# Own tiles and pieces of x and u written over 128 partitions instead of four quarters of 32

**Profile.** How to read it: one execution, slowest core, us unless ns; L and a number is a source line. 1 busy time by engine, 2 the same in 40 slices (tenths; PEclk the granted TensorE clock), 3 DMA queues, 4 the chain that set the end, 5 groups by cost and what they waited for, 6 DMA issues and landing times.

```text
span 415.0 us, 3779 instructions; the slowest of 8 cores (402.5 to 415.0 us)
## 1 busy us (share of the span) xinstructions
PE 240.2 (58%) x1304; PEld 115.0 (28%) x1304; DVE 184.9 (45%) x383; ACT 78.1 (19%) x138; POOL 131.0 (32%) x156
## 2 busy tenths in 40 slices
PE   0071286326926665953955292795965966757951
PEld 0020031003403211511521150352433533524520
DVE  0220621363331473346054336569577293349124
ACT  3042243223220632230153322030000000000000
POOL 4000046150251146222025422117537067342001
PEclk9998558665965958785796596595695989575955
DMA  8999999999999999999999999999999559965000
GB/s 179 213 219 214 222 220 257 267 266 258 263 265 253 263 265 265 265 269 264 267 264 265 271 261 278 336 354 317 336 337 268 219 145 292 336 206 156 0 0 25
DMA packets 29738, 99.81 MB, mean 241 GB/s; under 512 B 4562, under 2 KB 4818, under 8 KB 29202
## 3 DMA queue, kind: packets, MB, share of 16 engines
q0 software_dynamic: 15936, 57.02, 47.5%
q1 hardware_dynamic: 13778, 42.49, 41.9%
HBM read 99.24 MB, written 0.26 MB: 240 GB/s over the span
## 4 chain that ended last, share of the span: by engine, by line
DMA 51%; PE 13%; DVE 10%; issue 8%; another core or an unknown queue 8%; SPq 6%; POOL 2%; POOLq 0%; ACT 0%; DVEq 0%
DMA gathered_rows<-adj_part,list_of_quarters 47%; PE acc_groups L392 11%; DVE turned_rows L587 5%; DMA own_chunks<-adj_own 5%; SPq L328 4%; SPq L341 2%; PE acc_own L379 1%; POOL powered L916 1%; POOL gathered_rows L882 1%; PE end_z L423 0%; DVE in_tile L645 0%; DVE squares_and_eps L725 0%; POOLq L163 0%; DVE rsum L717 0%
## 5 line engine op out<-in xcount | busy, mean ns | idle before, releaser
L587 DVE STREAM_TRANSPOSE turned_rows<-gathered_rows 128x1024 f32<-128x1024 f32 x96 | 115.5, 1229 | 130.3 <-DMA gathered_rows<-adj_part,list_of_quarters 114.6
L882 POOL DMA_INDIRECT gathered_rows<-adj_part,list_of_quarters x96 | 91.8, 956 | 226.6 <-DVE turned_rows L587 129.8
L392 PE MATMUL acc_groups<-turned_rows,rhs_layer 128*64 128x256 f32 x768 | 114.4, 463 | 47.8 <-DVE turned_rows L587 42.3
L379 PE MATMUL acc_own<-own_chunks,rhs_layer 128*64 128x512 f32 x256 | 77.9, 736 | 46.1 <-DVE rhs_layer L576 23.5
L392 PEld LDWEIGHTS acc_groups<-turned_rows,rhs_layer 128*64 128x64 f32 x768 | 67.7, 169 | 99.0 <-DVE turned_rows L587 51.9
L528 ACT ACTIVATE x_own<-own_chunks 128x1024 bf16<-128x1024 f32 x64 | 67.6, 1056 | 145.2 <-DMA own_chunks<-adj_own 142.0
L379 PEld LDWEIGHTS acc_own<-own_chunks,rhs_layer 128*64 128x64 f32 x256 | 19.0, 161 | 77.5 <-issue 49.6
L535 ACT ACTIVATE acc_sb<-acc_groups 128x256 f32<-128x256 f32 x6 | 2.3, 383 | 169.3 <-PE acc_groups L392 130.8
L410 PE MATMUL small<-in_list,in_tile 128*128 128x112 bf16 (+4 forms) x64 | 6.2, 230 | 43.1 <-DVE in_list L650 43.1
L449 PE MATMUL acc_layer<-adj_late,hd_listed 128*64 128x512 f32 x48 | 19.6, 938 | 16.6 <-DVE hd_listed L752 16.6
L916 POOL TENSOR_TENSOR powered<-to_power,minus_half 128x4 f32<-128x4 f32 (+1 forms) x8 | 10.0, 1248 | 33.2 <-DVE to_power L727 33.1
(11 more groups left out here) (100 smaller groups left out, 105.5 us busy)
## 6 DMA issues: line engine op xcount, KB each, us to landing
own_chunks<-adj_own SPq DMA_DIRECT2D x128, 256.0 KB
own_chunks<-adj_own_own SPq DMA_DIRECT2D x4, 1024.0 KB
turned_rows<-u_tiles SPq DMA_DIRECT2D x8, 256.0 KB, 15.9
turned_rows<-x_tiles SPq DMA_DIRECT2D x8, 256.0 KB, 15.8
gathered_rows<-adj_part,list_of_quarters POOLq DMA_INDIRECT x96
x_own<-x_own SPq DMA_DIRECT2D x1, 256.0 KB, 7.5
out<-x_own SPq DMA_DIRECT2D x2, 128.0 KB, 1.8
x_listed<-x_rows,list POOLq DMA_INDIRECT x12
```

Source lines behind the costliest of these rows:

```text
L379: last = nc.tensor.matmul(acc_own[half * D:(half + 1) * D, :], rhs0[:, t, :], own_tile(t)[:, half * HALF:(half + 1) * HALF], start=(t == 0 ...
L392: last = nc.tensor.matmul(acc_groups[g % 2][half * D:(half + 1) * D, 0:GROUP], rhs0[:, NB * e + i, :], turned[:, u % TURN_SLOTS, i, :], st ...
L587: nc.vector.transpose(turned[:, u % TURN_SLOTS, :, Q * q:Q * (q + 1)], ring[:, m % RING, :].rearrange("p (b j) -> p b j", j=Q)).then_inc(t ...
L882: nc.gpsimd.indirect_dma_start(out=ring[:, m % RING, :], out_offset=None, in_=rows, in_offset=bass.IndirectOffsetOnAxis(ap=idx_quarter[:, ...
```

**Starting point.**

| | before |
|---|---|
| time, median of 3 | 417.7 us (413.95 to 418.28) |
| the profiled execution's time | 417.4 us |
| its span on the slowest core | 415.0 us |
| spans of the eight cores | 402.5 to 415.0 us |
| PE busy | 240.2 us (58%) |
| DVE busy | 184.9 us (45%) |
| ACT busy | 78.1 us (19%) |
| POOL busy | 131.0 us (32%) |
| DMA moved | 99.81 MB, mean 241 GB/s |
| mean granted TensorE clock, slowest core | 0.743 |

**Task.**

```python
def layer0(x, adj, u):
    keep = (u >= 0.1).astype(x.dtype)
    return adj @ (x * keep / 0.9)

def layer1(x, adj, W, b):
    a = adj + eye(n)
    d_is = where(isinf(sum(a, 1) ** -0.5), 0.0, sum(a, 1) ** -0.5)
    return maximum((d_is[:, None] * a * d_is[None, :]) @ (x @ W + b), 0.0)

x = layernorm(x + layer0(x, adj, u))
x = layernorm(x + layer1(x, adj, W, b))
```

**Modification.** A chunk of two own tiles was written by four transfers, one for each quarter of 32 partitions, with two rows of 4 KB a partition. Now it is written by two transfers, one for each tile, with one row of 4 KB for all 128 partitions. A piece of `x` or of `u` was written by four transfers, one for each quarter of partitions, with four runs of 2 KB a partition. Now it is written by four transfers, one for each run, with 2 KB for all 128 partitions. Where each byte lands stays as it was. The counts that the semaphores are waited for follow (two transfers of 16 for a chunk instead of four). The gathers, the last four chunks and all computation stay.

```diff
         def own_tile_in(t):
             c = t // CHUNK
-            return chunk_in[c % CHUNK_SLOTS], 16 * QUARTERS * (c // CHUNK_SLOTS + 1)
+            return chunk_in[c % CHUNK_SLOTS], 16 * CHUNK * (c // CHUNK_SLOTS + 1)
...
             def piece(e):
 
-                runs = KT // PARTS // QUARTERS
-                for a in range(QUARTERS):
-                    here = slice(Q * a, Q * (a + 1))
-                    tiles = slice(KT // PARTS * e + runs * a, KT // PARTS * e + runs * (a + 1))
-                    for at, source, arrived in ((2 * e, u_tiles, u_in[e]), (2 * e + 1, x_tiles, x_in[e])):
-                        sp.dma_start(staged[here, at, :].rearrange("k (r n) -> k r n", r=QUARTERS),
-                                     source[:, tiles, :].rearrange("(r k) t d -> k r (t d)", k=Q)).then_inc(arrived, 16)
+                for at, source, arrived in ((2 * e, u_tiles, u_in[e]), (2 * e + 1, x_tiles, x_in[e])):
+                    pieces = source.rearrange("(r k) (e a t) d -> e r a k (t d)", k=Q, e=PARTS, a=QUARTERS)
+                    to = staged[:, at, :].rearrange("p (r n) -> p r n", r=QUARTERS)
+                    for r in range(QUARTERS):
+                        sp.dma_start(to[:, r, :], pieces[e, r]).then_inc(arrived, 16)
...
                 if c < CHUNKS:
                     e, b = divmod(c * CHUNK, NB)
-                    for a in range(QUARTERS):
-                        sp.dma_start(slot[Q * a:Q * (a + 1), :, :], tiles_by_run[e, a, b:b + CHUNK, :, :].rearrange("b k r -> k b r")
-                                     ).then_inc(chunk_in[c % CHUNK_SLOTS], 16)
+                    for k in range(CHUNK):
+                        sp.dma_start(slot[:, k, :], tiles_by_run[e, :, b + k, :, :]).then_inc(chunk_in[c % CHUNK_SLOTS], 16)
                 else:
                     sp.dma_start(slot, adj_own_own[:, (c - CHUNKS) * CHUNK:(c - CHUNKS + 1) * CHUNK, :]
-                                 ).then_inc(chunk_in[c % CHUNK_SLOTS], 16 * QUARTERS)
+                                 ).then_inc(chunk_in[c % CHUNK_SLOTS], 16 * CHUNK)
```

**After the run.** Run time went up by 51.9%.

| | before | after |
|---|---|---|
| time, median of 4 each | 417.4 us | 631.5 us (630.5 to 636.3) |
| ratio to before | | 1.519, 95% interval 1.508 to 1.530 |
| the profiled execution's time | 417.4 us | 631.6 us |
| its span on the slowest core | 415.0 us | 629.8 us |
| DMA moved | 99.81 MB, 241 GB/s | 99.82 MB, 158 GB/s |

The account below looks back on a forecast made before the run. The prediction took DMA to bound the kernel where the change acts: 417.7 us, minus 61 for own tiles and pieces at 336 instead of 218 GB/s, plus 12 for holes, gives 369 us, range 352 to 392.

Parts of the forecast that it names:

- the low rate of 218 GB/s: Queue rate in slices 2 to 6, while only own tiles and pieces flow; blamed on the quartered writes.
- expect 336 once a transfer covers all partitions: Own tiles and pieces were to move at 336 GB/s instead of 218 once written over all partitions.
- the pattern for the new transfers: From slice 26, gathers plus the last own chunks, 1 MB each over 128 partitions, move 336 GB/s.
- The sum: 417.7 us before, minus 61 for faster own tiles and pieces, plus 12 for holes, makes 369 us.
- The strongest way to the other side: 218 GB/s come from SyncE's 4 KB rows or eight cores reading; rate stays, 419 us; within 1% had chance 0.06.
- A slower outcome: The whole kernel slower by over 1%, given a chance of 0.03.
- 12 us back for holes: In the shortened own-tile stretch, PE bursts, list steps and the ring leave holes in transfers, costing 12 us.
- the 61 that the rates alone give: Own tiles and pieces, 37.7 MB: 173 us at 218 GB/s, 112 at 336, so at most 61 us less.
- The last 100 us do not change: The kernel's last 100 us, already bound by PE, DVE and the gathers, were to stay as they were.

**Why the prediction was wrong.**

**The main cause.** A changed transfer runs on 4 of the 16 DMA engines. Its source has the outer dimension 4 (the quarters lie apart in HBM and do not merge), and the work is dealt out along it. Own tiles and pieces of x and u then move 103 GB/s at a DMA share of 0.26 instead of 217 at 1.05. The last product of an own tile starts at 493.5 us instead of 277.9, and these 215.6 us are the whole loss. Shown by taking only that away: the changed kernel with sources of one outer dimension of 128, read from copies stored in that order, with the same 128 partitions, rows, issues and waits, took 368.9 us. With a source of 8 x 16 for own tiles it took 465.9 us and moved 198 GB/s at a share of 0.50. With the 128 rows of a transfer spread 256 KB apart it took 374.0 us, so the place in HBM is not it. In stretches without gathers 4 or 5 packets are in flight at once in the changed kernel, 8 or 9 with the source of 8 x 16, and 16 or more in the kernel before. The small packets that end each engine's share fit the counts of 4, 8 and 16 a transfer exactly: with the rest of 2258 taken from the kernel before, they give the page's number in the changed kernel and in all six others.

On the number of engines the Trainium skill's page "DMA: Bandwidth & Descriptors", section "Why a DMA increments its semaphore by 16 and not by 1", has the rule: the largest k up to 16 that divides the slowest dimension of both access patterns. By that rule source 4 x 32 against 128 partitions gives 4. The trace agrees, with 64 x 4 + 16 x 4 = 320 small packets of own tiles and pieces where there were 2304.

**The step that failed.** The forecast put the low rate of 218 GB/s on the writing in quarters and said: "expect 336 once a transfer covers all partitions." The rate was taken to follow from the partitions written alone. It needs the engines too, and nothing in the forecast looked at how a transfer is dealt out to them. The last four chunks, which I took as the pattern for the new transfers, have a source whose first dimension is the 128 partitions. The changed ones have 4 x 32 as theirs, which stands in the diff. The sum went wrong from there: for 37.7 MB at 336 GB/s, 112 us, it should have read 37.7 MB at 104 GB/s, 363 us, against 173 before. That makes 608 us from 417.7. The other 24 us have the gathers as a likely cause: if their bytes are spread over 16 engines, a quarter of them needs the same four. That part was not tested alone.

**The strongest way to the other side** was given as 419 us: the rate would stay at 218 whatever was written. This missed too. A slower outcome had a chance of 0.03, and no mechanism among those weighed made the transfers slower than they were.

**The issues.** The forecast noted that the issues for own tiles are halved. This played no part in the loss: with the same halved number the kernel took 368.9 us. SyncE's issues went from 0.43 to 5.5 us at the median, in my reading because the queue behind them drained slowly.

**What held, if for another kernel.** The low rate of 218 GB/s did belong to the writing in quarters. With the same stored copies, written in quarters, own tiles and pieces moved 218 GB/s and the kernel took 414.2 us. Written over 128 partitions by 16 engines, they moved 325 to 343 GB/s and it took 368.9 us, the number forecast for the change. The Trainium skill's page "SBUF — State Buffer", section "Door 1: The DMA port swizzle (why `[64,N]` ≈ `[32,N]`)", lets partitions 0 to 31 reach 8 of 16 ports, about 218 GB/s. The 218 of these traces agree, while no run here tried 64 partitions. The forecast gave 12 us back for holes that bursts of PE, the list steps and the ring would leave in the transfers. In size this came out: the last own product starts at 229.3 us instead of 277.9, 48.6 us earlier, of the 61 that the rates alone give. The reason given was mostly not the one: from 55 to 228 us of that kernel the DMA share is 0.99, so there are hardly holes, but the busy engines move 321 GB/s and not 336. That the sum came out at 369 us is in this part luck. "The last 100 us do not change" held in every kernel: from the last own product to the end it is 137.1 us before, 136.3 in the changed kernel and 135.6 in that of 368.9 us. One line of the profile was misread, without weight for the outcome: the DMA engines were said to be 0.9 busy or more until about 340 us, but between about 320 and 340 us the share is 5 tenths.

**What to carry to other kernels.**

Before a transfer is reshaped, write down the outer dimension of both of its sides, source and destination, and not only the bytes and partitions: here 4, 8 and 16 engines gave 103, 198 and 325 to 343 GB/s over 128 partitions. A DMA share of a quarter or a half while an engine waits for DMA was the mark of it here, and the difference in small packets between two kernels, set against the number of transfers, confirmed it from their pages. Where quarters must lie apart in HBM, store what is streamed once more in the order in which it is written, or keep to transfers that have 32 or 128 in front on both sides, as those that ran on 16 engines here.

**What the runs showed of the hardware.**

- Sixteen engines that write 32 partitions each time move 217 to 218 GB/s and show as fully busy (share 1.05); four that write 128 partitions move 103 at 0.26. For each engine, while it is busy, that is 13 GB/s with 32 partitions, 25 with 128 partitions and four or eight engines, and 20 to 21 with 128 partitions and sixteen. So a full share does not say that the number of engines is the limit.
- With four engines 103 GB/s came from a mix of 2 KB and 4 KB rows (69% and 31% of the bytes), and with eight 198 GB/s from rows of 4 KB: about 25 GB/s an engine from this queue. Sixteen move 325 to 343, less than 16 times that.
- A few loaded engines seem to hold up the gathers too, which use all. With 8 engines for own tiles the kernel took 465.9 us, although own tiles moved 198 GB/s without gathers, not far below the 217 of before. This was not tested alone.
- Rows of 4 KB spread 256 KB apart gave nearly the time of rows next to each other (374.0 against 368.9 us).
